# A Mamba-2 block with two FFNs: the scan's preparation made during the gate's projection, the FFN's first loads made in the scan's last chunks

**Trace summary.** How to read it: one execution, slowest core, us unless ns; L and a number is a source line. 1 busy time by engine, 2 the same in 40 slices (tenths; PEclk the granted TensorE clock), 3 DMA queues, 4 the chain that set the end, 5 groups by cost and what they waited for, 6 DMA issues and landing times. The chain is left out here.

```text
span 2063.0 us, 25484 instructions; the slowest of 8 cores (2049.0 to 2063.0 us)
## 1 busy us (share of the span) xinstructions
PE 1731.8 (84%) x9528; PEld 831.6 (40%) x9528; DVE 897.2 (43%) x975; ACT 619.7 (30%) x801; POOL 491.7 (24%) x260
## 2 busy tenths in 40 slices
PE   1568888982992588888829979999999999999999
PEld 0324555430441244444414434444444444444443
DVE  3599765796206578878703433111111222221111
ACT  1433674641322555555503322111000111111000
POOL 6610572349504333433320222000000000000000
PEclk9988999996996589999969989999999999999999
DMA  9412230211122522222196767621622822211222
GB/s 180 134 41 82 83 123 32 41 23 18 67 77 71 156 96 93 73 85 75 69 204 168 197 168 171 100 41 48 188 102 92 153 41 41 41 16 29 102 102 102
DMA packets 93432, 192.24 MB, mean 93 GB/s; under 512 B 19280, under 2 KB 49104, under 8 KB 92048
## 3 DMA queue, kind: packets, MB, share of 16 engines
q1 hardware_dynamic: 45008, 145.25, 20.9%
q0 software_dynamic: 46640, 45.16, 15.0%
q10 hardware_dynamic: 1664, 0.20, 0.1%
HBM read 185.01 MB, written 50.73 MB: 114 GB/s over the span
## 5 line engine op out<-in xcount | busy, mean ns | idle before, releaser
L1449 PE MATMUL P<-F_x,F_w 128*128 128x512 bf16 (+1 forms) x2944 | 643.4, 381 | 38.2 <-DMA F_w<-w_u 38.2
L1449 PEld LDWEIGHTS P<-F_x,F_w 128*128 128x128 bf16 (+1 forms) x2944 | 289.2, 99 | 385.1 <-issue 45.8
L1540 DVE TENSOR_TENSOR F_h<-F_h,P 128x512 bf16<-128x512 bf16 (+1 forms) x184 | 126.5, 688 | 513.1 <-PE P L1449 479.0
L1501 ACT ACTIVATE F_h<-P 128x512 bf16<-128x512 f32 (+1 forms) x184 | 109.8, 596 | 671.3 <-PE P L1449 671.3
L1469 PE MATMUL P<-F_wd,F_h 128*128 128x512 bf16 x1024 | 226.4, 379 | 0.0
L1547 DVE SCALAR_TENSOR_TENSOR F_io<-P,F_io 128x1024 f32<-128x1024 f32 x32 | 39.2, 1225 | 282.9 <-PE P L1469 282.9
L1469 PEld LDWEIGHTS P<-F_wd,F_h 128*128 128x128 bf16 x1024 | 98.9, 98 | 123.8 <-issue 6.8
L444 PE MATMUL P<-Wx,u_own 128*128 128x512 bf16 x512 | 112.5, 383 | 41.0 <-POOL Wx L276 41.0
L1084 DVE TENSOR_TENSOR s_E<-s_E,s_G 128x512 bf16<-128x512 bf16 x128 | 119.5, 950 | 50.0 <-ACT s_E L1204 49.9
L958 PE MATMUL P<-wout,s_ynT 128*128 128x512 bf16 x512 | 129.1, 382 | 10.3 <-DVE s_xn L1108 8.2
L1306 POOL DMA_DIRECT2D F_w<-w_g x11 | 9.8, 892 | 535.2 <-PE P L1449 370.9
(11 more groups left out here) (177 smaller groups left out, 1907.8 us busy)
## 6 DMA issues: line engine op xcount, KB each, us to landing
stg<-x_own SPq DMA_DIRECT2D x32, 512.0 KB, 4.0
F_io<-s_dram SPq DMA_DIRECT2D x32, 512.0 KB, 3.9
F_w<-w_g POOLq DMA_DIRECT2D x10, 1024.0 KB, 12.7
F_w<-w_u POOLq DMA_DIRECT2D x10, 1024.0 KB, 18.5
stg<-x_pre SPq DMA_DIRECT2D x16, 512.0 KB, 4.0
Wx<-w_in POOLq DMA_DIRECT2D x8, 1024.0 KB, 17.3
sz_dram<-zst SPq DMA_DIRECT2D x32, 256.0 KB, 2.0
s_sz<-sz_dram SPq DMA_DIRECT2D x16, 512.0 KB, 3.2
```

What stands on the lines that cost most here:

```text
L1449: mm = e.matmul(pr[0:kw, ts(j, 512)], w[:, o:o + kw], xs, start=(dc == 0), stop=(dc == NDC - 1))
L1501: e.activation(Hh[0:kw, o:o + 512], pairs[u % 3][0:kw, 0:512], AF.Silu, scale=SCL if n == 0 else 1.0).then_inc(f_si, 1)
L1540: e.tensor_tensor(Hh[0:kw, o:o + 512], Hh[0:kw, o:o + 512], pairs[u % 3][0:kw, 512:1024], ALU.mult).then_inc(f_rel, 1)
```

**Old kernel.**

- median of 3 runs: 2065.85 us (2064.91 to 2067.7)
- the profiled execution: 2064.65 us, span of its slowest core 2063.0 us
- spans of the 8 cores: 2049.0 to 2063.0 us, clock granted 0.945 to 0.95
- PE busy: 1731.8 us (84%)
- DVE / ACT / POOL busy: 897.2 (43%) / 619.7 (30%) / 491.7 us (24%)

**Task.**

```python
xn = layernorm(x)
# Mamba-2 layer on xn
h = rmsnorm(xn) ; z, xBC, dt = split(h @ in_proj)         # 2048, 2304, 32 columns
xBC = silu(conv4(xBC) + conv_b) ; xs, B, C = split(xBC)   # 32 heads of 64, state 128
dt = softplus(dt + dt_bias) ; dA = exp(dt * A)
for t: H = H * dA[t] + dt[t] * B[t] (x) xs[t] ; y[t] = H @ C[t]
y = rmsnorm((y + D * xs) * silu(z)) ; h1 = xn + y @ out_proj
hn = rmsnorm(h1)
attn = h1 + (silu(hn @ gate) * (hn @ up)) @ down          # 2752 hidden
# FFN with integer weights on xn
ffn = (silu(xn @ wg) * (xn @ wu)) @ wd                    # 3072 hidden, scale 1/127
out = x + attn + ffn
```

**Patch.** The scan's buffers and semaphores are defined ahead of the first block, at other offsets, and R_S grows by 2 KB (a fourth place for E). Within the first block: ScalarE scales z's weights between its evacuations; its SiLU of conv f comes at position f+5 rather than f+3 (with two pauses), the last five within z; the scan's preparation follows the convs on VectorE and GpSimd, with its ScalarE steps after z's units 15 and 18 and its products and B transposes on TensorE after units 22 and 27; GpSimd's queue stores and loads the scan's rows and loads the output weights, of which ScalarE scales 12 after z's last 12 units. In the scan: the last chunk's state update is dropped; after the last scores GpSimd's queue loads the FFN's first weights, and SyncE's queue three of four groups of inputs as their places come free. In the FFN: inputs are four buffers, and the units of a weight group go through the tokens outside and the four slices inside (tiles_of); the rmsnorm's tiles begin 8 units later. For the earlier half, five of the convs (PC) rather than four are made on TensorE, and other ones.

```diff
-    PC = (3, 7, 11, 15)
+    PC = (1, 3, 5, 7, 12)
...
+    wst = xn_t
...
+    NWF = 12
+    def wout_load(e, f):
+        if f >= 2:
+            e.wait_ge(s_wo, f - 1)
+        e.dma_start(wst[f % 2][:, :], w_out[ts(f), :]).then_inc(s_wl[f % 2], 16)
+    def wout_scale(e, f):
+        e.wait_ge(s_wl[f % 2], 16 * (f // 2 + 1))
+        e.activation(wout[:, ts(f, DM)], wst[f % 2][:, :], AF.Copy,
+                     scale=c_ssmcol[:, f:f + 1]).then_inc(s_wo, 1)
...
# first block, GpSimd, after the own projection
-            for g in range(4):
-                e.wait_ge(z_l[g], 16)
-                for dc in range(NDC):
-                    mm = e.tensor_scalar(Wx[g][:, ts(dc, 512)], Wx[g][:, ts(dc, 512)],
-                                         nwcol[:, dc:dc + 1], None, ALU.mult)
-                mm.then_inc(w_sc, 1)
+            e.wait_ge(p_a, 2)
+            e.dma_start(bass.AP(gam_dram.tensor, 0, [[1, NH], [NH, NCH]]),
+                        gs[:, :], allow_slow_non_contiguous=True).then_inc(p_gd, 16)
+            e.wait_ge(p_v, 4)
+            e.wait_ge(p_rm, 2)
+            e.tensor_copy(Ll[0:96, :], Db[0:96, :]).then_inc(p_L, 1)
...
+            e.wait_ge(p_v, 12)
+            for g in range(3):
+                e.dma_start(bass.AP(lam_dram.tensor, g * NCH * NH * Q,
+                                    [[Q, NH], [NH * Q, NCH], [1, Q]]),
+                            bass.AP(T3, 32 * g * T, [[T, 32], [Q, NCH], [1, Q]])
+                            ).then_inc(p_st, 16)
+            e.wait_ge(p_L, 6)
+            for f in range(2):
+                wout_load(e, f)
+            e.wait_ge(p_st, 48)
+            e.wait_ge(b_mm, UN[(1, "z", 15, 0)] + 1)
+            for c in range(2):
+                lam_rows(e, c, p_rl)
+            for f in range(2, NWF + 2):
+                wout_load(e, f)
...
# first block, ScalarE
+            def z_weights(g, o):
+                e.wait_ge(z_l[g], 16)
+                for dc in range(o, o + 2):
+                    mm = e.activation(Wx[g][:, ts(dc, 512)], Wx[g][:, ts(dc, 512)], AF.Copy,
+                                      scale=nwcol[:, dc:dc + 1])
+                if o == 6:
+                    mm.then_inc(w_sc, 1)
...
             for f in range(3, 18):
-                evac(1, f, 0)
-                evac(1, f, 1)
-                silu(1, f - 3)
+                for h in range(2):
+                    evac(1, f, h)
+                    g = (f - 6) // 4
+                    if f >= 6 and (f - 6) % 4 < 2:
+                        z_weights(g, 4 * ((f - 6) % 4) + 2 * h)
+                if f <= 7:
+                    silu(1, f - 3)
+                elif f in (9, 10, 11, 12):
+                    silu(1, f - 4)
+                elif f >= 14:
+                    silu(1, f - 5)
             for v in range(2 * NTIL):
...
-                if v in (1, 3, 5):
-                    silu(1, 15 + v // 2)
+                if v < 4:
+                    z_weights(3, 2 * v)
+                if v in (2, 5, 8, 10, 12):
+                    silu(1, 13 + (2, 5, 8, 10, 12).index(v))
+                if v == 15:
+                    e.wait_ge(p_v, 2)
+                    e.activation(Db[0:96, :], Db[0:96, :], AF.Ln).then_inc(p_a, 1)
+                    e.activation(gs[:, :], bass.AP(La, Q - 1, [[T, 32], [Q, NCH]]),
+                                 AF.Exp).then_inc(p_a, 1)
+                if v == 18:
+                    e.wait_ge(p_v, 5)
+                    e.activation(Da[0:64, :], Da[0:64, :], AF.Exp).then_inc(p_w, 1)
+                if v >= 32 - NWF:
+                    wout_scale(e, v - 32 + NWF)
...
# scan, SyncE, in the loop over chunks
+                    if c == NCH - 1:
+                        e.wait_ge(s_hb, 2 * NCH)
+                        ffn_x(e, xf_dram, 0, f_x2[0])
+                    if c == NCH:
+                        e.wait_ge(s_sq, NCH)
+                        ffn_x(e, xf_dram, 1, f_x2[1])
+                        e.wait_ge(s_yt, 2 * NCH)
+                        ffn_x(e, xf_dram, 2, f_x2[2])
...
# scan, GpSimd, at its end (taken out of the FFN's block)
+                e.wait_ge(s_el, 8 * NCH)
+                for j in range(4):
+                    for w, src in ((0, w_g2), (4096, w_u2)):
+                        e.dma_start(bass.AP(WR[0], w + j * 128, [[8192, 128], [512, NDC], [1, 128]]),
+                                    bass.AP(src.tensor, j * 128, [[INTER2, 128], [128 * INTER2, NDC],
+                                                                  [1, 128]])).then_inc(f_w0[j], 16)
...
# FFN
+    def tiles_of(n, v):
+        g, r = divmod(v, 4 * NG)
+        kk = min(4, (NK2, NK1)[n] - 4 * g)
+        return 4 * g + r % kk, r // kk
```

More of the change, by code:

```diff
@@ L193, in build @@
     b_ms, b_pc, b_zo = sem("b_ms"), sem("b_pc"), [sem(f"b_zo{q}") for q in range(4)]
+    x_tok = [cv(f"s_x{p}", rs + 8192 + p * 4096, [128, DIN], BF16) for p in range(2)]
+    xn_t = [cv(f"s_xn{p}", rs + 16384 + p * 4096, [128, DM], F32) for p in range(2)]
+    Rl = [cv(f"s_R{p}", rs + 24576 + p * 8192, [128, NH * Q], BF16) for p in range(2)]
+    xw = cv("s_xw", rs + 40960, [128, DIN], BF16)
+    y3 = cv("s_y3", rs + 45056, [128, DIN], BF16)
+    ynT = cv("s_ynT", rs + 49152, [128, DIN], BF16)
@@ new lines, in build @@
+    E = [cv("s_E0", rs + 53248, [128, 1024], BF16), cv("s_E1", rs + 55296, [128, 1024], BF16),
+         cv("s_E2", rs + 92160, [128, 1024], BF16), cv("s_E3", OFF["lamT"], [128, 1024], BF16)]
+    diagD = cv("s_dD", rs + 57344, [128, DIN], BF16)
+    sz = [cv(f"s_sz{p}", rs + 62976 + p * 4096, [128, DIN], BF16) for p in range(2)]
+    pd = cv("s_pd", rs + 71168, [128, NCH * 64], F32)
+    B_tok = cv("s_B", rs + 75264, [128, NCH * DS], BF16)
+    H_bf = cv("s_Hb", rs + 79360, [128, DIN], BF16)
+    Ll = cv("s_L", rs + 83456, [128, T], BF16)
@@ new lines, in build @@
+    G = cv("s_G", rs + 87552, [128, NCH * Q], BF16)
+    wout = cv("wout", OFF["R_B"], [128, 16 * DM], BF16)
+    wst = xn_t
+    zp = cv("s_zp", OFF["R_E"] + 16 * CW * 2, [128, DIN], BF16)
+    gam = cv("s_gam", OFF["c_postw"], [128, NCH * NH], F32)
+    ssq = cv("s_ssq", OFF["devscr"], [128, 2], F32)
+    gs = cv("s_gs", OFF["s_gs"], [32, NCH], F32)
+    La = cv("s_La", rs + 71168, [128, T], F32)
+    T3 = cv("s_T3", rs + 79360, [128, T], BF16)
+    rm = cv("s_rm", rs + 57344, [128, T], BF16)
@@ new lines, in build, with xb @@
+    pair = [P0[:, 0:1024], P0[:, 1024:2048]]
+    p_st, p_rm, p_v = sem("p_st"), sem("p_rm"), sem("p_v")
+    p_a, p_w, p_wt, p_g, p_gv = sem("p_a"), sem("p_w"), sem("p_wt"), sem("p_g"), sem("p_gv")
+    p_b, p_bv, p_L, p_gd = sem("p_b"), sem("p_bv"), sem("p_L"), sem("p_gd")
+    p_sel, p_dD, s_wl, s_wo = sem("p_sel"), sem("p_dD"), [sem("s_wl0"), sem("s_wl1")], sem("s_wo")
+    p_rl, s_rl, s_hb = sem("p_rl"), [sem("s_rl0"), sem("s_rl1")], sem("s_hb")
+    NWF = 12
+    def xb(f, c):
+        o = f * CW + 3 + c * Q
+        return xbc[:, o:o + Q]
@@ new lines, in wout_load, with lam_rows @@
+    def wout_load(e, f):
[6 more added lines that the diff above has]
+                     scale=c_ssmcol[:, f:f + 1]).then_inc(s_wo, 1)
+    def lam_rows(e, c, done):
+        e.dma_start(Rl[c % 2][96:99, :],
+                    bass.AP(lam_dram.tensor, c * NH * Q,
+                            [[NCH * NH * Q, 3], [1, NH * Q]])).then_inc(done, 16)
@@ L220, in _ @@
                 e.dma_start(sz_dram[ts(i), ts(g, 1024)], zst[v % 4][:, :]).then_inc(b_zo[v % 4], 16)
+                if v == 17:
+                    for p in range(2):
+                        e.dma_start(Rl[p][0:96, :], sel_h).then_inc(p_sel, 16)
             for q in range(4):
@@ L272, in _ @@
                                 ).then_inc(z_l[g], 16)
-            for g in range(4):
-                e.wait_ge(z_l[g], 16)
-                for dc in range(NDC):
-                    mm = e.tensor_scalar(Wx[g][:, ts(dc, 512)], Wx[g][:, ts(dc, 512)],
-                                         nwcol[:, dc:dc + 1], None, ALU.mult)
-                mm.then_inc(w_sc, 1)
+            e.wait_ge(p_a, 2)
[5 more added lines that the diff above has]
+            e.wait_ge(p_v, 5)
+            e.wait_ge(p_L, 1)
+            e.tensor_tensor(Db[0:96, :], Db[0:96, :], Ll[0:96, :], ALU.subtract).then_inc(p_L, 1)
+            e.wait_ge(p_L, 2)
+            e.tensor_copy(Ll[32:64, :], Db[32:64, :]).then_inc(p_L, 1)
+            e.wait_ge(p_L, 3)
+            e.tensor_copy(Ll[64:96, :], Db[64:96, :]).then_inc(p_L, 1)
+            e.wait_ge(p_L, 4)
+            e.tensor_tensor(Db[64:96, :], Db[64:96, :], Ll[64:96, :], ALU.subtract).then_inc(p_L, 1)
+            e.wait_ge(p_L, 5)
+            e.tensor_copy(Ll[64:96, :], Db[64:96, :]).then_inc(p_L, 1)
+            e.wait_ge(p_gd, 16)
+            e.dma_start(gam[:, :], bass.AP(gam_dram.tensor, 0, [[0, 128], [1, NCH * NH]])
+                        ).then_inc(p_gd, 16)
+            e.wait_ge(p_v, 12)
[13 more added lines that the diff above has]
+                wout_load(e, f)
+            e.wait_ge(p_rl, 32)
```

(165 more changed lines are left out.)

178 lines of the change are left out of this document (14 added, 164 removed).

**Effect.** New time over old: 0.9409, so faster.

The ratio of the kernel after to the kernel before is 0.9409, with a 95% interval of 0.939 to 0.9427: 2065.85 x 0.9409 = 1944 us, 122 us less, where 1934 was predicted. The profiled execution took 1944.65 us, its slowest core 1943.0 us. In some runs of most of the kernels the cores of one die had a lower clock and took longer; the ratios leave these runs out, and the trace of the kernel with eight output weights is read on a core of the undisturbed die.

A forecast was written before the change was run, and what follows sets the result against it. TensorE, 84% busy, was taken to set the time wherever it has work. The terms -57 - 73 + 25 - 24 - 11 gave -140 us, of which 132 were taken: 1934 us, between 1905 and 1965.

The forecast's parts named there:

- three places: TensorE's waits: 41.0 us at z for GpSimd's scaling, 39.9 in the scan's preparation, 38.2 for the FFN's first weights.
- the pause before the FFN: Between scan and FFN: weights asked for in the scan's last chunk cut 38.2 us to about 14, -24 us.
- z starts earlier: At the gate's projection: the 41.0 us wait for GpSimd's scaling goes and convs are taken later, together -57 us.
- the later SiLU: Conv stage: ScalarE takes each conv two chunks of channels later, so z starts about 16 us earlier still.
- The preparation off the path: Before the scan: preparation under z removes 39.9 us, about 12 around it and 21 of output-weight scaling, together -73 us.
- Twelve of sixteen output weights scaled earlier: Scan's preparation: 12 of the 16 output-weight scalings leave the path, 0.75 x 28.6 = 21 us.
- Given back in z: Inside z: first output weights 15 to 20 us late, loads behind GpSimd's transfers, TensorE slow after the pause, +25 us.
- The rest: Regrouped FFN order, dropped last state update and the earlier half's fifth conv on TensorE, a few us each, -11 us.
- The choice of convs for TensorE in the earlier half: Earlier half: a fifth conv on TensorE saves a few us, within the -11 us.
- The regrouped FFN order: In the FFN: it may save some of the 14.2 us of the norm tiles, within the -11 us.
- The way to a slower kernel that I named: In z: ScalarE waits in order, preparation only moves, early FFN loads delay the scan's; near 2080 us, slower: 0.02.

**Why the prediction was right.**

The kernel takes 1944 us rather than 2066 because TensorE stands still far less in three places: forecast were 132 us less, measured 122. It comes this close in part by luck. The terms added up to 140 us, where the two spans differ by 120: the two largest were 7 and 18 us too large and the pause before the FFN 4, the smaller ones made good 10 of that, and 8 us had been taken off the sum without a reason. The main cause is in the stretch from the own projection to the scan's first chunks. There z's weights are scaled by ScalarE beside the convs and the scan's preparation runs under z; from the own projection's second group to the scan's third chunk the traces differ by 83 us (49.7 + 41.1 + 13.4 - 21.2). With the scaling put back on GpSimd the kernel took 39 us more, with the preparation put behind z 53 us more. The early FFN loads are worth 20 us of pause between the traces, and 31 us when they alone were taken back; 6 of the 11 us between the two are waits of the next units for their slices of weights, which the regrouped order wants at once. With the earlier half's old choice of convs put back the kernel took 16 us more.

- **z starts earlier, forecast -57, measured -49.7.** The 41.0 us of waiting for GpSimd went as forecast, though not all of them were the scaling: for some 14 GpSimd was still in a copy of three columns (last section), and with the scaling put back that copy held it again. Mis-sized was the later SiLU: I took two convs, 16 us, but TensorE could only win what it had been waiting, 8.2 us in ten waits for ScalarE's evacuations, of which 0.7 are left:

```profile
PE P L316 <- ACT xbc L612: 8.2, 10, 1.2
```

  After the change the projection runs back to back at 7.07 us for 32 matmuls and is itself the limit. The later SiLU was not tried alone.

- **The preparation off the path, forecast -73, measured -54.5.** Between z and the scan 49.3 us fell to 8.2; I had 52 for it, more than the whole stretch, and the change of blocks alone leaves 7.1 us of idle TensorE. Twelve of sixteen output weights scaled earlier were to give 21 us, and the first pass and chunks 0 and 1 became 13.4 us shorter. This was the most oversized term. Part of the scalings may have been hidden beside the scores, but no run shows it; with four of the twelve put back into the scan the same stretch took 7 us more.
- **Given back in z, forecast +25, measured +21.2.** This is the step that I was least sure of, and it happened as said: ScalarE stood 22.6 us for the first output weight, whose place the preparation holds to the end, TensorE stood 18 us behind it and then ran at a granted clock of 0.50 (5 us from 550 us on). With four fewer weights scaled in z, so that the first is wanted four units later, the wait was 3.8 us, which shows the cause; half of the 14 us came back in the scan's first pass and chunk 0, and the kernel's time, 5 us less, is not clear of the noise.

- **The pause before the FFN, forecast 38.2 to 14, measured 17.9.** That most of it goes was right; the reason for what stays was right only in part. I had the last store of h1 and the block's end stay, and beside the early loads they take 15.5 us together, 2.4 without them. But the store, issued at 938.2 us, has landed at about 947.8, and from 948 us to the block's end at 954.2 only one queue still moves data. It is GpSimd's, with the first weights: from 917 to 955 us it moves 2.10 MB, the eight loads of 256 KB. The DMA view of 917 to 955 us, and that of 948 to 954.2:

```profile
q0 software_dynamic: 8320, 2.10, 60.4%
```

```profile
DMA packets 1371, 0.34 MB, mean 55 GB/s; under 512 B 1371, under 2 KB 1371, under 8 KB 1371
...
q0 software_dynamic: 1371, 0.34, 62.9%
```

  On each of the eight cores TensorE's first matmul of the FFN comes 1.2 to 1.4 us after that queue's last packet, though the pause differs from 14.2 to 18.1 us. So the pause still ends with the weights, and a faster store alone would not shorten it; that reading was not tried in a run of its own. The store is slow all the same. The Trainium skill says in "DMA: Bandwidth & Descriptors" (Issuing engines are not separate DMA queues) that transfers issued by different engines run on the same 16 DMA engines and interleave. By that rule SyncE's store of 512 KB has to share with GpSimd's weights as well as with the inputs of its own queue; the trace agrees, in that the store takes 9.3 us beside both and 2.2 without.

- **The rest, forecast -11, measured about -17.** Here two errors met. The choice of convs for TensorE in the earlier half, which I put at a few us, gave 15.4: VectorE had held TensorE 11.9 us at the copy of B, and 0.3 after. Chunk 15, without its state update, became 2 us shorter. The regrouped FFN order, from which I hoped for some of the 14.2 us at the norm's tiles, gave nothing in total (both FFNs took 987.8 us before and 988.5 after): that wait went and one of 12.9 us for the fifth group of weights came. The trace's chain of waits leads from the norm's last store to it (start, duration, what):

```profile
1153.74 1.99 DMA hnT_dram<-F_hnT
...
1156.33 0.74 POOL F_wd L1386
...
1158.97 40.84 DMA F_w<-w_u
```

  GpSimd asks for the down weights and the fifth group only behind the norm, and the last of these loads takes 40.84 us. With the norm's tiles 8 units earlier that wait went, but waits of 11.8 and 8.4 us came in its place and the kernel was 11 us slower.

The way to a slower kernel that I named, all of the preparation's cost coming back inside z, did not come: 21 us came back, and the kernel took 53 us more when the preparation stood in the open behind z.

**What to carry to other kernels.**

Work that is moved under another stage is paid for at the first of its results that this stage itself waits for: here the first output weight, 18 us, because an engine that works in order was given it between two of its evacuations. When loads are asked for earlier, look at what the end of the stage still waits for: here it came only when the early loads themselves had landed, and beside them a store of 512 KB took 9.3 us rather than 2.2. And a fix in front of the bottleneck has to be sized by the idle time that is there, not by the work that is moved.

**What the runs showed of the hardware.**

GpSimd's copies of three columns (128x3, median 202 ns over 18 of them in the kernel after) can take 26.5 us, and in the kernel before 28.2. They lie behind a transfer that GpSimd issues and beside VectorE's convs, one after the other; in the run with z's scaling on GpSimd the copy ended at 465.10 us, when VectorE had just stopped at 464.94. In the kernel before VectorE stopped for that very copy, which then ended within 0.2 us. GpSimd's timeline, then VectorE's:

```profile
461.13 28.37 POOL L266 COPY xbc<-pads 128x3 bf16<-128x3 bf16 x2
489.49 52.31 POOL L276 TENSOR_SCALAR Wx<-Wx,nwcol_s 128x512 bf16<-128x512 bf16 x32
```

```profile
489.56 1.29 DVE L485 TENSOR_SCALAR acc<-xbc,c_convw 128x1024 bf16<-128x1024 bf16 x2 [0.22 <-POOL xbc L266]
```

So of the 41.0 us for which the kernel before waits at z, some 14 were this copy and 27 the scaling of two groups. The Trainium skill says in "SBUF — State Buffer" (SBUF: two separate sides) that VectorE and GpSimd share a pair of ports under an exclusive lock, held for a whole instruction; a VectorE instruction with two inputs from SBUF contends so with a GpSimd one that reads SBUF, and six of a conv's eight have two. By that rule GpSimd would wait for one of VectorE's instructions, about 1 us (eight in 7.97 us). The traces show the copy lasting through some 27 of them, and at the same place in the kernel after, also beside a conv, two copies took 1.73 us:

```profile
439.04 1.73 POOL L325 COPY xbc<-pads 128x3 bf16<-128x3 bf16 x2
```

What decides between the two, and whether it is these ports that hold the copy, was not tried.

The same scaling of 128x512 took 1.57 to 1.65 us on GpSimd and 0.71 us on ScalarE.
